# A seventh table looked up by TensorE, for the first 1,024 samples only

**Profile.** The page is one execution under the profiler, slowest core; times in us unless marked ns, Lnnn a source line. Parts: engine busy times, 40 slices in busy tenths (PEclk is TensorE's granted clock), DMA queues, the critical chain, the costliest instruction groups (busy, mean ns, idle before and its releaser), DMA issues.

```text
span 794.7 us, 18326 instructions
## 1 busy us (share of the span) xinstructions
PE 734.3 (92%) x6944; PEld 419.2 (53%) x6944; DVE 700.8 (88%) x1142; ACT 634.8 (80%) x1573; POOL 541.0 (68%) x542
## 2 busy tenths in 40 slices
PE   1895869899999999999999999999999999999996
PEld 0552123445556464656556566546455645666576
DVE  6984979989999989999999998998989999999862
ACT  1332459788998988888989989897979889898973
POOL 6887777777777777777777777777777777720000
PEclk9998989999999999999999999999999999999999
DMA  6738888788889788888878896878878788878300
GB/s 194 229 85 268 245 203 237 222 222 227 230 232 261 209 228 241 218 237 236 237 217 247 239 273 169 256 198 242 238 214 252 203 234 242 231 205 255 127 2 2
DMA packets 130904, 168.99 MB, mean 213 GB/s; under 512 B 99144, under 2 KB 112182, under 8 KB 114080
## 3 DMA queue, kind: packets, MB, share of 16 engines
q1 hardware_dynamic: 110756, 156.62, 67.1%
q0 software_dynamic: 16896, 8.68, 7.1%
q10 hardware_dynamic: 3164, 2.52, 1.1%
HBM read 156.03 MB, written 16.71 MB: 217 GB/s over the span
## 4 chain that ended last, share of the span: by engine, by line
DMA 26%; PE 25%; DVE 24%; ACT 13%; SPq 7%; issue 4%; POOL 1%; ACTq 0%; DVEq 0%
DVE blocks L827 20%; DMA copies<-xt 16%; PE hidden L455 9%; DMA emb<-in_tbl,ids_tile 8%; ACT arena L670 6%; PE sums L482 4%; PE hidden L569 4%; SPq L361 4%; PE sums L508 3%; ACT xdiag L658 2%; ACT hid_high L639 2%; DVE turned L859 2%; PE sums L526 2%; SPq L332 2%; ACT copies L688 1%
## 5 line engine op out<-in xcount | busy, mean ns | idle before, releaser
L422 POOL DMA_INDIRECT emb<-in_tbl,ids_tile x528 | 537.8, 1019 | 160.9 <-issue 101.8
L827 DVE TENSOR_TENSOR blocks<-copies 117x512 f32<-117x512 f32 x840 | 524.5, 692 | 57.3 <-DMA copies<-xt 24.0
L455 PE MATMUL hidden<-blocks,w_pairs 117*64 117x512 f32 x1792 | 430.8, 605 | 20.2 <-DVE blocks L827 18.4
L670 ACT ACTIVATE arena<-sums 64x480 f32<-64x480 f32 (+2 forms) x936 | 293.0, 313 | 38.8 <-PE sums L482 24.7
L455 PEld LDWEIGHTS hidden<-blocks,w_pairs 117*64 117x64 f32 x1792 | 144.5, 137 | 231.3 <-DVE blocks L827 113.9
L482 PEld LDWEIGHTS sums<-xdiag,turned 64*103 64x103 f32 x2000 | 99.3, 168 | 90.2 <-issue 54.7
L482 PE MATMUL sums<-xdiag,turned 64*103 64x78 f32 x2000 | 112.9, 257 | 13.2 <-ACT arena L670 10.9
L658 ACT ACTIVATE xdiag<-turned 32x468 f32<-32x468 f32 (+1 forms) x256 | 118.9, 464 | 3.1
L688 ACT ACTIVATE copies<-copies 117x2048 f32<-117x2048 f32 x32 | 61.2, 1912 | 54.4 <-DMA copies<-xt 34.9
L508 PE MATMUL sums<-arena,weights 128*64 128x128 f32 x1280 | 76.7, 275 | 1.3 <-DVE weights L920 1.3
L639 ACT ACTIVATE hid_high<-hidden 32x512 f32<-32x512 f32 x126 | 74.1, 588 | 2.2 <-PE hidden L455 0.3
(11 more groups left out here) (53 smaller groups left out, 292.7 us busy)
## 6 DMA issues: line engine op xcount, KB each, us to landing
copies<-xt SPq DMA_DIRECT2D x416, 312.0 KB
emb<-in_tbl,ids_tile POOLq DMA_INDIRECT x528
xt<-xt SPq DMA_DIRECT2D x16, 304.0 KB, 4.9
xt<-emb SPq DMA_DIRECT2D x30, 152.0 KB
xt<-emb SPq DMA_DIRECT2D x34, 104.0 KB
blocks<-hot_t SPq DMA_DIRECT2D x12, 256.0 KB, 5.5
xt<-emb SPq DMA_DIRECT2D x32, 56.0 KB
weights<-in_finals SPq DMA_DIRECT2D x1, 1728.0 KB, 9.7
```

The lines of the kernel that those rows point to most:

```text
L422: pool.indirect_dma_start(out=emb[u][:, f * D:(f + 1) * D], out_offset=None, in_=tables[f], in_offset=bass.IndirectOffsetOnAxis(ap=ids_til ...
L455: mm = nc.tensor.matmul(hidden[64 * c:64 * c + 64, k % 2, bank, :], w_pairs[0:ROWS, t, bank * HALF_HID:bank * HALF_HID + HID], blocks[0:RO ...
L670: op = nc.scalar.activation(out[:, :, cols].rearrange("p h (u b) -> p h u b", u=2), g[rows, i], ACT.Copy)
L827: op = nc.vector.tensor_tensor(blocks[0:ROWS, at + c, :], a[:, cols], b[:, cols], ALU.mult)
```

**Old kernel.**

| | us |
|---|---|
| median of 3 runs | 798.88 |
| lowest, highest | 796.19, 799.14 |
| span of the profiled execution | 794.7 |
| PE, DVE, ACT, POOL busy | 734.3, 700.8, 634.8, 541.0 |

**Task.**

```
e = stack([tbl_f[ids[:, f]] for f in range(39)], axis=1)     # 2048 samples x 39 features x 32
conv1  = einsum('bid,bjd,ijk->bkd', e, e, W1)                 # W1: 39 x 39 x 128
hidden = conv1[:, :64];  final1 = conv1[:, 64:]
conv2  = einsum('bid,bjd,ijk->bkd', e, hidden, W2)            # W2: 39 x 64 x 128
z = sum over d of concat([final1, conv2])                     # 2048 x 192
h = relu(concat([z, dense_ctx]) @ W_top1 + b_top1)            # 208 -> 512
h = relu(h @ W_top2 + b_top2);  y = h @ W_top3                # 512 -> 256 -> 1
```

**Change tried.** Feature 28 (another table of 1,000 rows) joins the looked-up ones, as number 6, but only for the first half of the samples: there are now 13 lookups, seven for the first 1,024 samples, six for the second. In tiles 0 to 7 POOL gathers 32 features, in tiles 8 to 15 it gathers 33 as before, feature 28 with them. The pacing of the gathers by strides divides by the tile's own number. The mask places are used in turn three at a time for the first six lookups; the share of gathers after which a lookup's masks may start is set anew, with eleven memsets, not ten. The looked-up rows of the first half are kept in a part of `turned` behind the masks, those of the second half in a tensor of their own. The transfers of kept rows carry seven features in tiles 1 to 7 and six in tiles 8 to 15.

```diff
@@ -46,23 +46,25 @@
 SPREAD = 2 * sum(GROUPS[:2])
 DENSE = 16
 
-HOT = [0, 4, 10, 13, 16, 26]
+HOT = [0, 4, 10, 13, 16, 26, 28]
 ORDER = HOT + [f for f in range(F) if f not in HOT]
 N_HOT = len(HOT)
-N_HOT_1000 = 6
+N_BOTH = 6
+N_HOT_1000 = 7
 HOT_P = 125
 HOT_C = [8 if n < N_HOT_1000 else 10 for n in range(N_HOT)]
 HALF_B = B // 2
-LOOKUPS = 2 * N_HOT
-ONES_BEFORE = list(itertools.accumulate([0] + HOT_C + HOT_C))
+LOOKED_UP = [(n, 0) for n in range(N_HOT)] + [(n, 1) for n in range(N_BOTH)]
+LOOKUPS = len(LOOKED_UP)
+ONES_BEFORE = list(itertools.accumulate([0] + [HOT_C[n] for n, h in LOOKED_UP]))
 INDICES = 8
 TABLES = 5
 RAW_WORDS = max(HOT_C) * D
 PART_WORDS = 3 * RAW_WORDS
 RAW_AT = (N_HOT - TABLES) * PART_WORDS
 TURNED_FREE = LOOKUPS - 1
-ONES_PLACE = [j if j < 3 else 0 if j % 2 else 2 for j in range(LOOKUPS)]
-GATHERED_BY = [5 + 5 * j // 2 for j in range(2, LOOKUPS)]
+ONES_PLACE = [0, 1, 2, 0, 1, 2] + [2 if j % 2 else 0 for j in range(6, LOOKUPS)]
+GATHERED_BY = [5 + 9 * j // 4 for j in range(2, LOOKUPS)]
 ONES_LAST = [max((i for i in range(j) if ONES_PLACE[i] == ONES_PLACE[j]), default=None) for j in range(LOOKUPS)]
 
 PARTS = [slice(0, 19), slice(19, 32), slice(32, F)]
@@ -137,7 +139,7 @@
         act1 = sb("act1", [P, T1 // P, P], F32)
         act2 = sb("act2", [P, T2 // P, P], F32)
         y_col = sb("y_col", [P, TILES], F32)
-        rows = sb("rows", [P, 2, TILES // 2, N_HOT, D], F32)
+        late_rows = sb("late_rows", [P, TILES // 2, N_BOTH, D], F32)
         row_number = sb("row_number", [P, 18], F32)
         stack = sb("stack", [P, D], BF16)
         paced = sb("paced", [P, len(GATHERED_BY)], F32)
@@ -152,8 +154,11 @@
         some = blocks[:, :, :].rearrange("p a b -> p (a b)").bitcast(I16)
         hot_index = [some[:, j % INDICES * HALF_B:(j % INDICES + 1) * HALF_B] for j in range(LOOKUPS)]
         turned_words = turned[:, :, :, :].rearrange("p u r f -> p (u r f)")
+        behind_ones = max(HOT_C) * HALF_B // 2
+        early_rows = turned_words[:, behind_ones:behind_ones + TILES // 2 * N_HOT * D].rearrange("p (t n d) -> p t n d", n=N_HOT, d=D)
+        rows = [early_rows, late_rows]
         ones_places = [arena[0:HOT_P, :], copies[0:HOT_P, 4:6, :].rearrange("p a b -> p (a b)"), turned_words[0:HOT_P, :]]
-        hot_ones = [ones_places[ONES_PLACE[j]][:, 0:HOT_C[j % N_HOT] * HALF_B // 2].bitcast(BF16).rearrange("p (c n) -> p c n", c=HOT_C[j % N_HOT])
+        hot_ones = [ones_places[ONES_PLACE[j]][:, 0:HOT_C[LOOKED_UP[j][0]] * HALF_B // 2].bitcast(BF16).rearrange("p (c n) -> p c n", c=HOT_C[LOOKED_UP[j][0]])
                     for j in range(LOOKUPS)]
         hot_in = turned_words[:, 0:N_HOT * TILES].bitcast(I32)
         hot_narrow = turned_words[:, N_HOT * TILES:2 * N_HOT * TILES].bitcast(I16)[:, 0:N_HOT * TILES]
@@ -229,7 +234,6 @@
         N_GROUPS = len(GROUPS)
         PAIRS_A_CHUNK = STEPS * BANKS
         PAIRS_A_TILE = 2 * PAIRS_A_CHUNK
-        GATHERS = F - N_HOT
 
         def pairs_done(chunk, t, bank):
 
@@ -255,10 +259,14 @@
 
             return chunk == CHUNKS - 1 or chunk == CHUNKS - 2 and j == N_GROUPS - 1
 
+        def looked_up(tile):
+
+            return N_HOT if tile < TILES // 2 else N_BOTH
+
         def gathers(tile, s):
 
             part = PARTS[s]
-            return (part.stop - max(part.start, N_HOT)) * (tile // 2 + 1)
+            return sum(part.stop - max(part.start, looked_up(t)) for t in range(tile % 2, tile + 1, 2))
 
         def spills_landed(u, p):
 
@@ -289,8 +297,8 @@
             def index(j):
                 if j >= INDICES:
                     sp.wait_ge(ones_ready, ONES_BEFORE[j - INDICES + 1])
-                h = j // N_HOT
-                sp.dma_start(hot_index[j], hot_t[j % N_HOT, h * HALF_B:(h + 1) * HALF_B].partition_broadcast(P)
+                n, h = LOOKED_UP[j]
+                sp.dma_start(hot_index[j], hot_t[n, h * HALF_B:(h + 1) * HALF_B].partition_broadcast(P)
                              ).then_inc(hot_index_loaded[j % INDICES], 16)
 
             def load_hot_rows(tile):
@@ -301,7 +309,8 @@
                     sp.wait_ge(spilled[u], spills_landed(u, tile // 2))
                 if tile in (1, TILES // 2):
                     sp.wait_ge(hot_kept[tile // (TILES // 2)], 16)
-                sp.dma_start(emb[u][:, 0:N_HOT * D], hot_kept_rows[tile]).then_inc(hot_rows_loaded[u], 16)
+                n = looked_up(tile) * D
+                sp.dma_start(emb[u][:, 0:n], hot_kept_rows[tile, :, 0:n]).then_inc(hot_rows_loaded[u], 16)
 
             def next_ids(p, u):
                 sp.wait_ge(gathered[u][len(PARTS) - 1], 16 * gathers(2 * p + u, len(PARTS) - 1))
@@ -437,9 +446,10 @@
                 pool.wait_ge(ids_loaded[u], 16 * (tile // 2 + 1))
                 pool.wait_ge(xt_ready, tile - 1)
                 pool.wait_ge(spilled[u], spills_landed(u, tile // 2))
-                for at, f in enumerate(range(N_HOT, F)):
+                some = range(looked_up(tile), F)
+                for at, f in enumerate(some):
                     if at:
-                        pool.wait_ge(strides, strides_until(tile - 2) + 1 + at * strides_of(tile - 2) // GATHERS)
+                        pool.wait_ge(strides, strides_until(tile - 2) + 1 + at * strides_of(tile - 2) // len(some))
                     gather(u, f)
 
         @block.tensor
@@ -555,7 +565,7 @@
                 mm.then_inc(y_done, 1)
 
             def look_up(j):
-                n = j % N_HOT
+                n = LOOKED_UP[j][0]
                 if j >= 2:
                     pe.wait_ge(hot_staged, j - 1)
                 if j < N_HOT:
@@ -741,19 +751,19 @@
                                      ACT.Copy).then_inc(hot_staged, 1)
 
             def copy_rows(j):
-                n, h = j % N_HOT, j // N_HOT
+                n, h = LOOKED_UP[j]
                 act.wait_ge(hot_summed, j + 1)
                 if h == 0:
                     nc.scalar.activation(emb[0][:, n * D:(n + 1) * D], sums[:, j % 4, 0:D], ACT.Copy).then_inc(hot_first, 1)
                 skip = 0 if h else 1
-                nc.scalar.activation(rows[:, h, skip:TILES // 2, n, :],
+                nc.scalar.activation(rows[h][:, skip:TILES // 2, n, :],
                                      sums[:, j % 4, skip * D:TILES // 2 * D].rearrange("p (t d) -> p t d", d=D), ACT.Copy).then_inc(hot_copied, 1)
 
             def keep(h):
-                act.wait_ge(hot_copied, N_HOT * (h + 1))
-                skip = 0 if h else 1
-                act.dma_start(hot_kept_rows[h * TILES // 2 + skip:(h + 1) * TILES // 2].rearrange("t p n -> p t n"),
-                              rows[:, h, skip:].rearrange("p t n d -> p t (n d)")).then_inc(hot_kept[h], 16)
+                act.wait_ge(hot_copied, LOOKUPS if h else N_HOT)
+                skip, n = (0, N_BOTH) if h else (1, N_HOT)
+                act.dma_start(hot_kept_rows[h * TILES // 2 + skip:(h + 1) * TILES // 2, :, 0:n * D].rearrange("t p n -> p t n"),
+                              rows[h][:, skip:].rearrange("p t n d -> p t (n d)")).then_inc(hot_kept[h], 16)
 
             load_table(0)
             act.dma_start(row_number[:, :], hot_rows).then_inc(hot_consts_loaded, 16)
```

**Estimate beforehand.** POOL's gather queue was taken to bind at 43.5 us a tile, the compute side close behind at 42.3. Gathers -10.64 and masks +0.4 gave -10.2; the meeting chains left -9.3: 798.88 to 789.6 us, range 786.9 to 794.4.

**Effect.** Run time went down by 1.3%.

| | before | changed |
|---|---|---|
| median, us | 799.14 (5 runs) | 787.07 (785.97 to 788.93, 5 runs) |
| span of the profiled execution | 794.7 | 785.7 |
| last gather ends | 702.16 | 691.46 |
| turn of tile 15 | 720.05 | 711.85 |

The ratio is 0.9872, 95% interval 0.9852 to 0.9892: between 8.6 and 11.8 us faster. All ratios and ranges here are of fast runs alone; one of the five of before, at 858.4, was slow and is left out. Measured a second time beside other kernels, the changed kernel had 787.45, the kernel before 796.86 (24 runs), and the ratio was 0.9885 (0.9861 to 0.9909). In what follows the turn of a tile is the start of DVE's `turn_x` for it, and the lag is the time from the end of a tile's last gather to its turn.

The account below looks back on a forecast made before the run.

Parts of the forecast that it names:

- POOL is the bound: POOL's gather queue is never held; its period of 43.5 us a tile binds, 1.2 us above the compute side's.
- Gathers saved: Tiles 0 to 7 issue 32 gathers, not 33: 10.64 us less queue, last gather 10.2 us earlier after mask cost.
- The masks beside the gathers: Eight more DVE mask instructions beside POOL in the lookup phase cost the gathers 0.4 us, bounds 0 and 3.3.
- The price of 3.3 us a lookup: Upper bound, rival 2: the eight masks shut POOL out for 8 x 0.41 us; time 791.6, chance 0.05.
- The start: One more lookup moves everything of tile 0 by 3.9 us; tile 2's turn comes at 160.5.
- The compute side's period: PE with DVE needs 42.3 us a tile: DVE work 40.3 plus about 2.0 of waits for PE.
- rival 1: PE becomes the bound earlier: compute period 42.67 us a tile, so only -4.8 us, 794.1; chance 0.24.
- The two chains meet: At tile 15's turn: compute side 710.4, gather side 709.85 with unchanged lag; last turn at about 710.7, -9.3 us.
- The tail behind the last turn: From tile 15's turn to the end: keeps its length of 74.6 us.
- From span to time: Median of before, 798.88, lies 4.2 us above its span 794.7; span 785.4 predicted, time 789.6.
- The guards: Stride pacing on PE ties tile t's gathers to tile t-2's matmuls; 6 us or more of room is left.

Follow-up runs that it names:

- e1: Kernel before with the first gathered feature's gather left out in tiles 0 to 7, no seventh lookup: 786.02 us against 797.35, ratio 0.9852.
- e6: Changed kernel with the store of the second half's looked-up rows issued after tiles 0 and 1: 788.85 us, ratio 0.991.
- e8: The changed kernel itself, run again beside three others: 787.45 us, ratio 0.9885 to the kernel before.
- e5: Changed kernel with the seventh table looked up for both halves, 14 lookups and 32 gathers in all 16 tiles: 790.07 us, ratio 0.9915.
- e7: Changed kernel with both the fourteenth lookup and the later store of the second half's looked-up rows: 791.21 us, ratio 0.9927.
- e3: Changed kernel with its 13 lookups, but feature 28 still gathered in all 16 tiles (528 gathers): 800.04 us, ratio 1.0023.
- e4: Kernel before with three features' gathers left out in all 16 tiles, 30 gathers a tile: 782.79 us, ratio 0.9819.
- e2: Kernel before with one feature's gather left out in tiles 8 to 15 instead of 0 to 7: 790.98 us, ratio 0.9921.

**Why the prediction was right.**

Predicted span 785.4, measured 785.7; predicted time 789.6, measured 787.1. The mechanism was right: POOL bound, the compute side took over near 42.3 us a tile, and the two met near the end. That the span came out within 0.3 us is partly luck: the start came 2.2 us earlier than forecast, the lag at the end was 2.5 us longer, the tail 0.8 shorter, and these partly cancelled. Point by point:

*POOL is the bound.* Shown: e1 takes eight gathers out and adds only two early memsets and the waits for them, and the time falls by 11.8 us.

*Gathers saved.* The last gather ends 10.7 us earlier, for 10.2 forecast. Other executions with the same eight gathers out have 7.9 (e6), 11.3 (e1) and 11.6 (e8), so a single profile can't confirm it to half a microsecond.

*The masks beside the gathers*, 0.4 us taken, bounds 0 and 3.3. With 12 lookups the 64 gathers of tiles 0 and 1 end at 94.30 (e1), with 13 at 93.79, 93.89 and 94.84 (changed, its second run, e6), with 14 at 95.36 and 96.35 (e5, e7). The thirteenth shows no cost beyond this spread, the fourteenth 1 to 2 us. In e3, with 66 gathers, it is 1.8. So between 0 and 2. In the prediction the lower bound rested on a mean step of 1.31 us for the gathers of 52 to 64 us; POOL's timeline of before gives 1.40. There the step is 1.47 up to 61 us, and from 61.00 on, with the last mask done at 60.3, it is 1.25. By the same timeline it is 1.53 from 20 to 52 us. So masks beside the gathers do cost, some 7 us from 20 to 61 us, or 0.6 us a lookup (an estimate from these steps, over some eleven lookups), and the 0.4 was a little low. The price of 3.3 us a lookup isn't borne out: in the first 52 us of the changed kernel the gathers' mean is 1.18 us of busy time (39.0/33) beside masks that run nearly all the time, and 1.01 later. The Trainium skill's "SBUF — State Buffer", section "SBUF: two separate sides", has VectorE in a two-port mode lock GpSimd out for a whole instruction. No run shows which mode the masks run in, and a gather's rise from 0.94 to 1.28 us is less than one mask's 0.41, so a lock of one instruction's length isn't excluded either. What is shown is that eight masks in a row don't shut POOL out for their whole 3.3 us.

*The start.* This step was off. I moved everything of tile 0 by 3.9 us. The last lookup's matmuls began at 64.14 and not 60.65, 3.5 later, but the first turn moved by 0.65 and tile 2's by 1.1 (158.26, for 160.5 forecast). DVE's first two groups of products, before and then changed, show where the rest stayed:

```profile
69.83 2.50 DVE L827 TENSOR_TENSOR blocks<-copies 117x512 f32<-117x512 f32 x4 [9.55 <-DMA copies<-xt]
73.85 2.50 DVE L827 TENSOR_TENSOR blocks<-copies 117x512 f32<-117x512 f32 x4 [1.52 <-DMA copies<-xt]
...
69.39 2.53 DVE L837 TENSOR_TENSOR blocks<-copies 117x512 f32<-117x512 f32 x4 [5.62 <-DMA copies<-xt]
74.45 2.53 DVE L837 TENSOR_TENSOR blocks<-copies 117x512 f32<-117x512 f32 x4 [2.53 <-DMA copies<-xt]
```

The first group needs copies 0 and 1, whose loads don't wait for the lookups, and it starts at nearly the same time in both. Only the second needs copy 2, loaded behind the last lookup, and the first turn stands behind it. From the end of the last lookup to this second group it took 9.6 us before, but 6.7 and 6.4 in the changed kernel's two profiles, and 7.5 in e5. So the lookup was paid in part by faster loads. Over all profiles the first turn is at 72.7, 75.4, 76.2 and 76.3 with 12 lookups (e4, e2, e1, before), at 76.9, 77.0, 78.0 and 78.5 with 13, and at 82.2 and 82.6 with 14. The means move by 2.5 and 4.8, 3.6 a lookup. These are different kernels, and e4, the earliest, has three gathers fewer in front of its first tile. Why the loads took so long in before isn't settled; moving the store of kept rows away (e6) didn't make them faster.

*The compute side's period.* 42.3 forecast from one tile's waits; 42.41 here, 42.37 in e4, 42.34 in e5. This is the step the whole forecast rested on, and rival 1 (42.67 or more) is out for this kernel: that stretch had 0.95 us of "issue" idle, which the forecast had read in another tile as SP held by the gathers. It is the period while copies of x arrive in time. Where they don't, tiles take longer: 43.5 in e2's profile, 42.6 to 42.8 for tiles 2 to 4 in e7's.

*The two chains meet.* Forecast: compute 710.4, gathers 709.85, the last turn at 710.7. With what was measured: 158.26 + 13 x 42.41 = 709.6, and 691.46 + 18 to 20.5 = 709.5 to 712; the turn came at 711.85, 1.15 later than forecast, held by the gathers from tile 11 on. The lag in the middle was 23.0 to 23.6, for "24 or more" forecast, since the start came earlier; at tile 15 it was 20.4 and not 18 to 19. The forecast had carried over tile 15's own 17.9, the lowest of the 18 to 20.5 that it had read. In the second run it was 19.1, and the span 783.5. The tail behind the last turn is 73.85 us, not 74.6, and 73.8 to 73.9 in every other profile but before's. That took 0.8 us off again.

*From span to time.* The 2.5 us by which the predicted time was high are here: I put the 4.2 us between the median and the span of before on top. The changed kernel's runs have 1.8 us around the span (787.51 for 785.7). By that, 794.7 belongs to a low run of before, near 796.5, and 785.4 + 1.8 is 787.2. The measured 787.07 lies only 0.2 us above the lower end of the stated range, 786.9, so the range held narrowly. The fall forecast was 9.3 us; the medians of the first table differ by 12.1, but before's median of many runs is 797.35 and 796.86, and by the ratios the fall is 10.2 and 9.2.

*The rest.* The guards had the room that was claimed: the pacing holds POOL at a lag of 34 (e4), 8 us above the most seen in the changed kernel (26.0, tile 0).

**What to carry to other kernels.**

An engine that is busy 68% of the time can be the bound: look at the gaps between its instructions, and if each is the same small number whatever the releaser (0.30 us here, against 1.21 where e4 truly waits), nothing holds the engine and its queue is the bound. Then work out the period of the next chain from a tile in which the first one happened to hold nothing, because it caps the gain: here the first eight gathers gave 10 us, and the next eight (e5) nothing, less the price of the lookup. Where two chains are near each other, relieve the bound early in the run rather than late: the lead is used later. The same eight gathers gave 11.8 us early (e1) and 6.3 late (e2). And one profile is one execution: an agreement to less than a microsecond can be made of errors that cancel.

**What was not expected of the hardware.**

The profile of one program repeats well, its time not always. The changed kernel's two profiles have the first turn at 76.91 and 77.02, and tile 2's at 158.26 and 157.22. Before and e2, the same program up to tile 8, have 76.26 and 75.37, and 157.13 and 156.29. So a start repeats to about 1 us, and a tile whose loads arrive in time to 0.1 us (42.29 to 42.42 in e5, tiles 2 to 13). But the times of one kernel can lie some 10 us apart: 789.1 to 800.0 in e2 and 785.5 to 796.2 in e7, while e1's five lie within 0.8 us. The one such long run with a profile, e2's at 800.04, has the late copies of x shown there. Why some runs have them is open.

A gather's price also varies by execution: from about 390 us on, 232 took 234.4 us busy in e6 and 231 took 230.9 in the changed kernel's second run, 1.010 against 1.000 us each: 2.5 us over these alone.
